# Six query loads of the first body move from SyncE's queue to ScalarE's, ahead of ScalarE's first constants

**Trace summary.** One profiled execution on the slowest core, in us unless ns is written; L12 is line 12 of the kernel. 1 busy time (PEld: TensorE's weight loads), 2 busy tenths in 40 slices (PEclk: granted clock), 3 DMA queues, 4 the chain that ended last, 5 costly groups with the idle time before them and its releaser, 6 DMA issues.

```text
span 1275.6 us, 54029 instructions
## 1 busy us (share of the span) xinstructions
PE 1176.6 (92%) x21394; PEld 748.4 (59%) x21394; DVE 1072.1 (84%) x2738; ACT 951.6 (75%) x2482; POOL 674.9 (53%) x895
## 2 busy tenths in 40 slices
PE   6479999999999999999999999999999837899996
PEld 3334656555565656565555556565544317899996
DVE  8479899999999999999899999999999444677774
ACT  5426988888887878788888878787877814677774
POOL 2162437556483847565664838474632333555564
PEclk9768999999999999999999999999999957999998
DMA  8242132222313131322223131313220513333331
GB/s 190 51 72 81 48 78 74 77 82 58 97 49 98 41 105 60 89 78 71 85 58 93 52 97 42 106 50 98 79 69 27 155 63 91 88 100 104 105 100 47
DMA packets 79582, 102.42 MB, mean 80 GB/s; under 512 B 15964, under 2 KB 73171, under 8 KB 78910
## 3 DMA queue, kind: packets, MB, share of 16 engines
q1 hardware_dynamic: 70192, 78.62, 22.9%
q0 software_dynamic: 8416, 20.22, 5.1%
q10 hardware_dynamic: 762, 0.55, 0.1%
HBM read 60.90 MB, written 39.00 MB: 78 GB/s over the span
## 4 chain that ended last, share of the span: by engine, by line
PE 70%; DVE 15%; issue 4%; ACT 3%; POOL 3%; DMA 1%; another core or an unknown queue 0%; SPq 0%; POOLq 0%; DVEq 0%; ACTq 0%
PE psum L1170 39%; PE psum L1235 13%; DVE half_max L1031 11%; PE psum L1306 7%; PE psum L1316 7%; PE psum L1175 2%; ACT arena L784 2%; DVE stats L892 1%; DVE rows L966 1%; PE psum L1297 1%; PE psum L1190 1%; POOL arena L392 1%; DMA arena<-max_rows 1%; POOL out_dram L696 1%
## 5 line engine op out<-in xcount | busy, mean ns | idle before, releaser
L1031 DVE TENSOR_REDUCE half_max<-psum 128x1 f32<-128x373 f32 x1536 | 759.9, 533 | 62.8 <-PE psum L1170 54.8
L784 ACT ACTIVATE arena<-psum 128x373 f32<-128x373 f32 (+1 forms) x1536 | 654.5, 489 | 153.5 <-PE psum L1170 138.8
L1170 PE MATMUL psum<-k_rows,arena 96*32 96x373 bf16 x6144 | 519.1, 329 | 14.6 <-DVE half_max L1031 6.7
L1170 PE MATMUL psum<-arena,k_rows 98*32 98x373 bf16 x6144 | 516.2, 326 | 13.2 <-ACT arena L784 8.0
L1235 PE MATMUL psum<-arena,values 128*32 128x373 f32 (+1 forms) x3072 | 313.2, 479 | 0.2
L1170 PEld LDWEIGHTS psum<-k_rows,arena 96*32 96x32 bf16 x6144 | 174.6, 96 | 189.4 <-DVE half_max L1031 99.6
L1170 PEld LDWEIGHTS psum<-arena,k_rows 98*32 98x32 bf16 x6144 | 176.8, 95 | 180.5 <-ACT arena L784 77.4
L607 POOL DMA_INDIRECT routed_rows_dram<-rows,pos_i x96 | 96.6, 1006 | 170.7 <-PE psum L1170 106.0
L696 POOL DMA_INDIRECT out_dram<-arena,slot_id x102 | 115.3, 1131 | 96.7 <-DVE arena L1135 60.0
L1235 PEld LDWEIGHTS psum<-arena,values 128*32 128x32 f32 (+1 forms) x3072 | 98.9, 110 | 19.9 <-issue 1.9
L838 ACT COPY arena<-psum 128x128 f32<-128x128 f32 x102 | 27.1, 265 | 77.3 <-PE psum L1297 45.2
(11 more groups left out here) (192 smaller groups left out, 1445.2 us busy)
## 6 DMA issues: line engine op xcount, KB each, us to landing
arena<-q_parts_dram SPq DMA_DIRECT2D x192, 93.2 KB, 2.4
k_rows<-k_parts_dram SPq DMA_DIRECT2D x192, 93.2 KB, 2.4
arena<-routed_rows_dram SPq DMA_DIRECT2D x102, 130.0 KB
q_parts_dram<-q_part SPq DMA_DIRECT2D x48, 186.5 KB
k_parts_dram<-k_part SPq DMA_DIRECT2D x48, 186.5 KB, 1.9
arena<-in_x_t_dram SPq DMA_DIRECT2D x3, 703.1 KB, 17.3
seq<-in_w_dram SPq DMA_DIRECT2D x1, 2048.0 KB
seq<-in_w_dram SPq DMA_DIRECT2D x8, 256.0 KB
```

Of the source, the lines that this page charges most:

```text
L784: nc.scalar.activation(probs[0:kn(kt), G % N_P, j, :], st_bank[s % N_ST][0:kn(kt), 0:HALF], ACT.Exp).then_inc(s_exp, 1)
L1031: nc.vector.tensor_reduce(half_max[:, m:m + 1], mx_bank[m % N_MX][:, 0:HALF], AX.X, ALU.max)\
L1170: last = nc.tensor.matmul(dst[n:n + m], weights[:, n:n + m], moving, start=start, stop=stop)
```

**Old kernel.**

| | us |
|---|---|
| median of 3 executions | 1277.64 |
| lowest, highest | 1276.2, 1277.69 |
| the profiled execution, its own time | 1277.37 |
| its span in the trace | 1275.6 |

**Computes.**

```python
y = relu(einsum("blf,of->blo", patches, W) + b)          # patches: 5 frames x 23 features, 746 rows
h = (y - mean) * rsqrt(var + 1e-5) * gamma + beta        # mean, var over all sequences and frames
xn = layernorm(h)
qp, kp, vp = (split_heads(xn @ W.T + b) for (W, b) in ((Wq, bq), (Wk, bk), (Wv, bv)))   # 8 heads of 16
probs = softmax(einsum("bhqd,bhkd->bhqk", qp, kp) * dh ** -0.5)
h = h + merge_heads(einsum("bhqk,bhkd->bhqd", probs, vp)) @ Wo.T + bo
xf = layernorm(h)
logits = xf @ Wr + br
idx, gate = top_1(logits)                                # gate: softmax over the one kept logit
h = h + gate * (relu(xf @ W1[idx] + b1[idx]) @ W2[idx] + b2[idx])
```

**Modification.** In the first body (i = -2) the six loads of the first four heads' queries are issued by ScalarE, at the start of its body -1, after a wait for the three query stores and ahead of `constants()`. SyncE no longer issues them there: it stores key parts 1 and 2 and goes on to the six key loads. From body -1 on SyncE does all as before. The load itself is now a function that either engine calls.

```diff
--- before.py
+++ after.py
@@ -404,6 +404,13 @@
             engine.wait_ge(s_split, done + 2)
             ops.tensor_tensor(part[:, 2, :], rest[:, :], part[:, 1, :], ALU.subtract).then_inc(s_split, 1)
 
+        def load_part(engine, par, g, name, n, part):
+
+            dst, src = {"Q": (q_rows, q_dram), "K": (k_rows, k_dram)}[name]
+            engine.dma_start(dst[par][DH * n:DH * (n + 1), GH * g:GH * (g + 1), 0:L],
+                             src[64 * g:64 * (g + 1), part, :].rearrange("(h j) t -> j h t", j=DH))\
+                  .then_inc(s_ld[g], 16)
+
         def pad_regions(engine, experts):
 
             engine.wait_ge(s_tab, 1)
@@ -465,15 +472,12 @@
             sp.dma_start(rows_dram[DEAD:DEAD + D, :], pad_row[:, :]).then_inc(s_pad, 16)
 
             def load_parts(par, g, name, wanted, i, steps):
-                dst, src, parts = {"Q": (q_rows, q_dram, Q_PARTS), "K": (k_rows, k_dram, K_PARTS)}[name]
-                for n, part in enumerate(parts):
+                for n, part in enumerate({"Q": Q_PARTS, "K": K_PARTS}[name]):
                     if part in wanted:
                         step = next(steps)
                         if 0 <= i + step // STEPS < B:
                             sp.wait_ge(s_st, scores(i, step))
-                        sp.dma_start(dst[par][DH * n:DH * (n + 1), GH * g:GH * (g + 1), 0:L],
-                                     src[64 * g:64 * (g + 1), part, :].rearrange("(h j) t -> j h t", j=DH))\
-                          .then_inc(s_ld[g], 16)
+                        load_part(sp, par, g, name, n, part)
 
             def store_q(i, parts):
                 for part in parts:
@@ -491,12 +495,13 @@
                 sp.dma_start(k_dram[:, part, :], k_part[:, part, :]).then_inc(s_k_w[part], 16)
 
             def load_first_heads(i, par):
-                sp.wait_ge(s_q_w, (i + 2) * 48 + 48)
                 steps = iter(LOAD0_AT)
-                load_parts(par, 0, "Q", (0, 1, 2), i, steps)
-                for part in range(3):
-                    if is_body(i, FIRST_BODY) and part > 0:
-                        store_k(i, part)
+                if is_body(i, FIRST_BODY):
+                    store_k(i, 1)
+                    store_k(i, 2)
+                else:
+                    sp.wait_ge(s_q_w, (i + 2) * 48 + 48)
+                    load_parts(par, 0, "Q", (0, 1, 2), i, steps)
                 for part in range(3):
                     sp.wait_ge(s_k_w[part], (i + 2) * 16 + 16)
                     load_parts(par, 0, "K", (part,), i, steps)
@@ -773,6 +778,9 @@
 
             def body(i, par):
                 if is_body(i, FIRST_BODY + 1):
+                    act.wait_ge(s_q_w, 48)
+                    for n, part in enumerate(Q_PARTS):
+                        load_part(act, 1 - par, 0, "Q", n, part)
                     constants()
                 for s in range(STEPS):
                     if live(i, 0):
```

**Outcome.** About level: a run takes 0.15% more time than it did.

The changed kernel takes 1279.82 us, the kernel before 1277.66 us beside it (medians of 41 and 42 executions). The ratio is 1.0015, with a 95% interval from 1.0009 to 1.0021: slower by 1.9 us, between 1.2 and 2.7 (the two medians are 2.2 us apart). The profiled execution of the changed kernel has a span of 1279.4 us, 3.8 us above the one of before. 0.96 us of that was there before the change acts: VectorE's first six L392 (the last step of the first sequence's layer normalisation) start at 47.17 us instead of 46.21, after a stage that the two kernels have in common and that waits for the input.

What follows compares the result with a forecast made beforehand. The prediction took the constants and next normalisation, through GpSimd, to bound the pipe's fill, with slack in the key loads. The late constants sum to +2.2 us, giving 1279.9 us, 1278.3 to 1282.0 in 8 of 10 cases.

Steps and rivals of the forecast that it cites:

- Which path sets the end: Pipe fill, on TensorE: key maxima end at 74.45 us, transposes are released at 75.93, so the constants set the end.
- The price of an issue on ScalarE: ScalarE, from 58.49 us: six query loads issued before the copy of `wo_t`, at 2.67 / 6 = 0.44 us each.
- The copy of `wo_t`: ScalarE's L769 starts near 61.2 us instead of 57.83; TensorE's L1248 starts at about 61.5, 2.2 us late.
- Nothing gives it back: From the constants through normalisation to transposes (about 78.1 us instead of 75.93) and behind them, no slack: sum +2.2 us.
- a later rise: Longer idle time ahead of 78 us may delay the clock's rise from 0.50 to 1.00, adding a little to +2.2 us.
- a stretch at full clock gained by luck: Shifted work keeps full clock where it now falls, saving over 2.2 us, near 1276 us; faster by over 0.2%: chance 0.07.
- it let the maxima begin as soon as TensorE is free: Key path on TensorE: loads start about 2.7 us earlier, maxima begin near 67.8 us and end long before the transposes.

**Why the prediction was right.**

The cause of the 1.9 us (1.2 to 2.7) is that ScalarE spends 2.76 us on issuing six query loads before it copies `wo_t`, on which the constants and with them the layer normalisation of the next sequence depend. The change made slower the path that sets the end of the filling stage, and faster one that had slack. With the same loads issued on the same queue directly behind the constants the kernel took 1274.22 us against 1274.33 us of the kernel before, timed beside it. With SyncE's new order of stores and loads alone it took 1274.53 us. With twelve loads ahead of the constants instead of six it took 1279.56 us, 0.37% more than before (0.26% to 0.47%).

In what follows, a position is counted from VectorE's first six L392, the last step of the first sequence's normalisation, which start between 46.21 and 48.34 us in the six traces, before the change acts.

- Which path sets the end: the prediction took the constants and the normalisation, and not the key loads, because TensorE stood 1.5 us idle between the maxima that the loads release and the transposes that GpSimd releases. That held. In the changed kernel this idle time grew to 4.20 us, and the chain of waits has one longer link, 16.10 us instead of 13.64, ahead of GpSimd's update of `h_wr`.
- The price of an issue on ScalarE: it was taken from SyncE's six loads, 0.44 us each. It was 2.76 us for six, 0.46 each. The Trainium skill, in "DMA: Bandwidth & Descriptors", section "Issuing engines are not separate DMA queues", says that starting DMAs from several engines only saves the sequencer's time to start them, and calls that time usually small relative to the DMA itself. The trace agrees (0.46 us, beside at least 6.8 us from issue to landing for the later loads of this stage), and yet it is this small time that decides here: 2.7 us were saved on SyncE's path, where there was slack, and 2.76 us spent on ScalarE's, where there was none.
- The copy of `wo_t` was to be 3.4 us late and TensorE's product behind it 2.2 us, since the product had waited for VectorE's sum `bo_all` until 1.2 us after the copy's end anyway (58.10 to 59.30 us in the kernel before), which hides that much. They were 3.55 and 2.40 us late. With only the wait for the stores put ahead of the constants the copy was 0.65 us late and the product not at all: a lateness of 0.65 us hides behind VectorE's sum, and what is left of the issues shows. That rests on one trace; the times of that kernel (1275.84 us, ratio 0.9994 to 1.0016) are too wide to say it.
- Nothing gives it back: the transposes were 2.45 us late (2.2 forecast). Up to the first scores it is 3.09 us in this pair of traces, whose executions are 3.8 us apart where the medians are 2.2. The further 0.64 us is not shown to be the change's. The changed kernel's trace has a second stretch at half clock there, which the one of before does not have (the third number from the end is the granted clock; in the kernel before it is 1.00 from 84 to 100 us):

```profile
98.00:100.00 2.00, 1.72 (x28) 1.04 (x32) 1.97 (x7) 0.00 (x0) 1.08 (x1) 0.67 0.04 8
100.00:102.00 2.00, 2.00 (x36) 1.36 (x29) 1.58 (x6) 0.48 (x1) 0.00 (x0) 0.50 0.00 0
```

In it the 24 matmuls of the second half of the values take 1.50 us instead of 0.83. The kernel with the loads behind the constants has such a stretch too (0.50 between 98 and 100 us), with the same longer way from the transposes to the scores (26.35 us against 25.71 before) and no higher median. The kernels with SyncE's order alone, with twelve loads ahead and with the wait alone do not have it.

- The clock: the prediction allowed for a later rise and, on the other side, for a stretch at full clock gained by luck. The rise from half to full clock, placed by the granted clock of slices of 2 us, came 5.7 us behind the transposes instead of 7.3, so in this pair the longer idle time did not delay it against the work; the second stretch at half clock, about 3.4 us long by the granted clock of the slices, took back more than that gave. One trace of each kernel settles neither case: in the four other kernels the rise came between 3.6 and 8.1 us behind the transposes, 8.1 us both where TensorE had been idle longest (with twelve loads ahead) and where only SyncE's order had changed. The forecast's nearness to the measured time (1279.9 and 1279.82 us) is therefore in part luck; what the traces bear out is the lateness that it added up, 2.2 us forecast and 2.40 and 2.45 us measured.
- Where the prediction was loose: it let the maxima begin as soon as TensorE is free, since the key loads would start 2.7 us earlier. SyncE did issue them 2.8 us earlier, and the last issue ended 3.8 us earlier, but the maxima began only 0.8 us earlier (22.64 instead of 23.41 us) and still waited 0.81 us for a load. It made no difference to the sum, as that path had slack.

**What to carry to other kernels.**

A DMA issue is work of the engine that issues it (here 0.44 to 0.46 us each): before one is moved to another engine, look at what stands next in that engine's list and who waits for it. Compare the slack of both paths at the point where they meet. If the issues have to go to the busy engine, put them behind the operation that others wait for; here this took away all of the measured cost (1274.22 us against 1274.33), but it also took up the slack of the loads.

**What the runs showed that was not expected.**

Loads that are issued earlier do not land as much earlier when the DMA engines are full. The mean busy share of the 16 DMA engines was 1.04, 1.11 and 1.11 from 62 to 66, 70 and 74 us in the changed kernel, and 1.04, 1.10 and 1.10 in the kernel before. From the start of the first of the twelve urgent loads (first four heads) to the first maximum that waits for them it took 11.1 us before (58.49 to 69.62), 10.3 us in the changed kernel (59.54 to 69.81), 11.0 us with ScalarE's query loads behind the constants, and 10.5 us with all loads on SyncE and only its order of stores and loads changed: nearly the same, however they were issued.

The exception is the kernel in which ScalarE issues all twelve: 14.2 us (59.51 to 73.68). The urgent loads are followed by twelve more for the other four heads, which nobody wants yet. On one queue these stand behind the urgent ones. In this kernel SyncE issues them from 63.18 us on, while ScalarE is still issuing the urgent key loads:

```profile
62.33 2.82 ACTq L410 DMA_DIRECT2D k_rows<-k_parts_dram  x6
63.18 2.67 SPq L410 DMA_DIRECT2D arena<-q_parts_dram  x6
65.89 2.77 SPq L410 DMA_DIRECT2D k_rows<-k_parts_dram  x6
```

Counted from the six L392, the last urgent issue ended 2.1 us earlier than in the kernel before (17.75 instead of 19.85 us), and yet the first maximum came 2.9 us later (26.28 instead of 23.41). The Trainium skill, in "DMA: Bandwidth & Descriptors", section "Queues, rings and completion order", says that each DMA engine serves the queues that have work in turn, packet by packet; the urgent loads that land later beside a second queue of loads nobody wants agree with it. No run here isolates it: the order and the times of issue changed too, and the engines moved less in this trace (124 and 127 GB/s from 66 to 70 and 74 us) than before (151 and 158).

For the twelve later loads, and only for these, the view of the line that issues the loads has the time from issue to landing; first before, then changed, then with the query loads behind the constants:

```profile
DMA to landing us min/median/max: 3.9/4.6/5.4
```

```profile
DMA to landing us min/median/max: 6.8/7.4/7.8
```

```profile
DMA to landing us min/median/max: 8.9/10.2/11.1
```

With only SyncE's order of stores and loads changed it grows too, to 5.4, 6.4 and 7.2 us, and there all 24 loads are on one queue as before, only issued within 11.2 us instead of 13.2. So a longer landing time by itself does not point to the second queue.

The kernel before had medians of 1277.66 us beside the changed kernel and 1274.33 us beside the four experiments. This shift of 0.26% between two sets of executions is larger than the effect, so only ratios to the executions made beside a kernel mean anything here.
